# Attention in an fp32 block: the products of exponentials and V issued as one burst of four output strips a head

**Profile.** The page is one execution under the profiler, slowest core; times in us unless marked ns, Lnnn a source line. Parts: engine busy times, 40 slices in busy tenths (PEclk is TensorE's granted clock), DMA queues, the critical chain, the costliest instruction groups (busy, mean ns, idle before and its releaser), DMA issues. The chain is left out here.

```text
span 2181.4 us, 29882 instructions
## 1 busy us (share of the span) xinstructions
PE 1830.9 (84%) x8948; PEld 1148.3 (53%) x8948; DVE 1041.1 (48%) x2837; ACT 723.1 (33%) x1123; POOL 530.0 (24%) x610
## 2 busy tenths in 40 slices
PE   7979964779889689688787798887289999999997
PEld 3569732233334234233333343333179999999996
DVE  4577522646655456466366456643323333333332
ACT  1111111244334333323333334332044444444442
POOL 1150011211312502503324224041611122221222
PEclk9999996699898889889889889997589999999999
DMA  3520003132312522623425225131587777777872
GB/s 90 139 97 1 1 13 99 59 113 81 101 47 74 205 68 54 206 72 108 150 57 193 63 71 195 44 116 50 202 332 234 249 267 259 238 234 243 272 256 33
DMA packets 159455, 293.72 MB, mean 135 GB/s; under 512 B 31441, under 2 KB 135285, under 8 KB 152062
## 3 DMA queue, kind: packets, MB, share of 16 engines
q1 hardware_dynamic: 138182, 239.02, 33.4%
q0 software_dynamic: 21184, 53.69, 8.4%
HBM read 196.49 MB, written 95.77 MB: 134 GB/s over the span
## 5 line engine op out<-in xcount | busy, mean ns | idle before, releaser
L1237 DVE TENSOR_REDUCE mx<-ringR 128x1 f32<-128x512 f32 x512 | 336.4, 687 | 316.0 <-PE ringR L1724 313.5
L911 ACT ACTIVATE PT<-ringS 128x1024 f32<-128x1024 f32 x256 | 262.2, 1024 | 547.3 <-PE ringS L1735 547.2
L1749 PE MATMUL bankO<-PT,Va 128*32 128x512 f32 x1024 | 300.1, 668 | 56.5 <-DMA Qs<-qk_scratch 45.6
L1724 PE MATMUL ringR<-Ks,Qs 108*128 108x512 bf16 x512 | 214.9, 422 | 74.4 <-DVE mx L1237 46.5
L1483 DVE TENSOR_TENSOR Gl<-GF,Gh 128x512 fp32r<-128x512 f32 x171 | 118.3, 693 | 328.6 <-ACT Gh L1031 328.6
L1674 PE MATMUL ringS<-xn,wt 128*128 128x512 f32 x1026 | 265.6, 394 | 1.4 <-DVE xn L1474 1.4
L1724 PEld LDWEIGHTS ringR<-Ks,Qs 108*128 108x128 bf16 x512 | 50.9, 100 | 357.9 <-DVE mx L1237 153.7
L782 POOL DMA_INDIRECT out_y<-et,xg x76 | 123.1, 1620 | 475.7 <-DVE et L1498 458.3
L1026 ACT ACTIVATE GF<-ringS,b1s 128x512 f32<-128x512 f32 x171 | 117.9, 689 | 309.6 <-PE ringS L1676 307.7
L1674 PEld LDWEIGHTS ringS<-xn,wt 128*128 128x128 f32 x1026 | 186.5, 189 | 35.4 <-DVE xn L1474 1.8
L1735 PE MATMUL ringS<-Qs,Ks 111*128 111x512 bf16 x512 | 169.8, 416 | 0.0
(11 more groups left out here) (316 smaller groups left out, 3084.9 us busy)
## 6 DMA issues: line engine op xcount, KB each, us to landing
wt<-split_scratch SPq DMA_DIRECT2D x57, 1824.0 KB, 12.0
split_scratch<-rec SPq DMA_DIRECT2D x36, 608.0 KB, 4.6
Qs<-qk_scratch SPq DMA_DIRECT2D x192, 72.0 KB
xr<-slot_scratch SPq DMA_DIRECT2D x19, 704.0 KB, 5.6
qk_scratch<-prt SPq DMA_DIRECT2D x96, 126.0 KB
xg<-slot_scratch SPq DMA_DIRECT2D x19, 592.0 KB, 3.9
Ks<-qk_scratch SPq DMA_DIRECT2D x32, 216.0 KB
raw<-in_w SPq DMA_DIRECT2D x36, 144.0 KB, 3.0
```

Source lines behind the costliest of these rows:

```text
L911: act.activation(PT[:, h % 2, 2 * k:2 * k + 2, :], ST[k][:], ACT.Exp, scale=SCALE)\
L1237: v.tensor_reduce(mx[:, q, s, t:t + 1], R[t % 2][:], AX.X, ALU.max, negate=True).then_inc(S["smax"], 1)
L1724: mm(r[:], Qs[0:KROWS, h, t * 128:(t + 1) * 128], Ks[0:KROWS, h, :], start=True, stop=True)\
L1749: last = mm(OB[0][at:at + STRIP, :], Va[:, kt, h, :], PT[:, half, kt, :], start=(k == 0), stop=(k == 1))
```

**Old kernel.**

- time, median of three runs: 2193.36 us
- the profiled execution's own time: 2183.2 us
- its span: 2181.4 us
- PE (TensorE matmul) busy: 1830.9 us, 84%
- DVE (VectorE) busy: 1041.1 us, 48%
- ACT (ScalarE) busy: 723.1 us, 33%
- L1749, product of exponentials and V: 1024 records, busy 300.1 us, mean 668 ns
- L1237, row maxima: 512, busy 336.4 us, mean 687 ns
- L919, copy of the output bank, one of them: 0.59 us
- mean granted TensorE clock: 0.914

**Computes.**

```python
h = _modulate(_ln(x), sh_msa, sc_msa)
qkv = (h @ w_qkv + b_qkv).reshape(B, N, 3, nh, hd).transpose(2, 0, 3, 1, 4)
q, k, v = (qkv[0], qkv[1], qkv[2])
attn = jax.nn.softmax(jnp.einsum('bhqd,bhkd->bhqk', q, k) * hd ** (-0.5), axis=-1)
o = jnp.einsum('bhqk,bhkd->bhqd', attn, v).transpose(0, 2, 1, 3).reshape(B, N, C)
o = o @ w_proj + b_proj
x = x + g_msa[:, None, :] * o
...
moe = jnp.einsum('te,etc->tc', cw, eo).reshape(B, N, C)
return x + g_mlp[:, None, :] * moe
```

**Patch.** TensorE's burst at the start of a slot is left out (but for a sequence's first head). In the middle of the slot one burst now holds the second half of head h - 10 and the first half of head h - 9: four matmuls, or eight records, on the four strips of the bank, with the strips taken in the order 0, 64, 32, 96 (mirrored for odd heads). It waits for the exponentials of both halves, and for the copy of the head that used the strips before. ScalarE copies each head's 64 partitions by themselves, so there are twice as many copies of half the height, and the semaphore `avT` counts heads in place of pairs.

```diff
-            def av_out(i, p):
+            def av_out(i, h):
 
-                act.wait_ge(S["av_ps"], i * 32 + (4 * p + 4))
-                if p or not fixed(i, 0):
+                p, half = h // 2, h % 2
+                act.wait_ge(S["av_ps"], i * 32 + (2 * h + 2))
+                if half == 0 and (p or not fixed(i, 0)):
                     act.wait_ge(S["tok_ps"], i * 8 + p)
-                act.activation(oTh[:], OB[0][:], ACT.Copy).then_inc(S["avT"], 1)
+                act.activation(oTh[64 * half:64 * half + 64, :], OB[0][64 * half:64 * half + 64, :], ACT.Copy).then_inc(S["avT"], 1)
...
-            def m_av(i, h, k):
-
-                p, half = h // 2, h % 2
-                if h == 0 and k == 0:
-                    pe.wait_ge(S["v_sb"], i * NT + NT)
-                if half == 0 and k == 0 and (p or not fixed(i, 0)):
-                    pe.wait_ge(S["avT"], i * 8 + p)
-                pe.wait_ge(S["expd"], i * 32 + (2 * h + k + 1))
-                for kt in (2 * k, 2 * k + 1):
-                    at = 64 * half + STRIP * (kt % 2)
-                    last = mm(OB[0][at:at + STRIP, :], Va[:, kt, h, :], PT[:, half, kt, :], start=(k == 0), stop=(k == 1))
-                last.then_inc(S["av_ps"], 1)
+            def m_av(i, halves):
+
+                for h, k in halves:
+                    if h == 0 and k == 0:
+                        pe.wait_ge(S["v_sb"], i * NT + NT)
+                    if k == 0 and (h >= 2 or not fixed(i, 0)):
+                        pe.wait_ge(S["avT"], i * NH + (h - 1))
+                    pe.wait_ge(S["expd"], i * 32 + (2 * h + k + 1))
+                for n in range(2):
+                    for h, k in halves:
+                        kt, at = 2 * k + n, 64 * (h % 2) + STRIP * n
+                        last = mm(OB[0][at:at + STRIP, :], Va[:, kt, h, :], PT[:, h % 2, kt, :], start=(k == 0), stop=(k == 1))
+                        if n == 1:
+                            last.then_inc(S["av_ps"], 1)
+
+            def m_av_step(i, h):
+
+                m_av(i, ((h, 1), (h + 1, 0)) if h + 1 < NH else ((h, 1),))
...
-                wait_apart(pe, S["avT"], i * 8 + (p + 1))
+                wait_apart(pe, S["avT"], i * NH + (2 * p + 2))
...
-                    if av:
-                        m_av(*av, 0)
+                    if av and av[1] == 0:
+                        m_av(av[0], ((0, 0),))
                     m_scores(i, h, 0)
...
                     if av:
-                        m_av(*av, 1)
+                        m_av_step(*av)
                     m_scores(i, h, 2)
```

More of the change, by code:

```diff
@@ L957, in sequence @@
                         exps(*st, 1)
-                    if av and h % 2:
-                        av_out(av[0], av[1] // 2)
+                    if av:
+                        av_out(*av)
                     if h % 4 == 0 and (h or not first):
@@ L996, in _ @@
                     exps(NB - 1, h, 1)
-                if h % 2:
-                    av_out(NB - 1, (h - 2) // 2)
+                av_out(NB - 1, h - 2)
                 if h == 8:
@@ L1883, in _ @@
                     m_tok(NB - 1, (h - 3) // 2)
-                if h - 2 < NH:
-                    m_av(NB - 1, h - 2, 0)
                 if h < NH:
@@ L1888, in _ @@
                 if h - 2 < NH:
-                    m_av(NB - 1, h - 2, 1)
+                    m_av_step(NB - 1, h - 2)
                 if h < NH:
```

**Forecast.** In the attention TensorE is the busy engine, its in-order stream waiting for VectorE's row maxima and two DMA round trips. About 94 heads x 0.5 us = 47 us saved gives 2147 us, range 2105 to 2183.

**After the run.** The kernel now needs 1.4% more time.

The changed kernel takes 2223.43 us (median of four, 2218.33 to 2227.97) against 2191.68 us for the kernel before in the same session: ratio 1.0138, 95% interval 1.0093 to 1.0182. It is slower, by some 30 us. Each run further on is set against its own rounds of the kernel before, so its ratio counts, and not its time beside 2191.68 us. The profiled execution took 2221.1 us.

What follows compares the result with a forecast made beforehand.

Steps and rivals of the forecast that it cites:

- four strips run side by side: Merged burst of exponentials times V: if four strips stream together as two do, it costs about 1.0 to 1.1 us, not 1.96.
- the 0.9 us a head that was forecast: TensorE time a head gives back when the new burst replaces 1.96 us of bursts: about 0.9 us.
- The product whose 0.92 us served as that of full width: Full-width fp32 product of the same 512 columns, 2.76 / 3 = 0.92 us, taken to show a burst's two strips already run together.
- about 0.5 us a head would reach the end: Average saving per head after VectorE's other work, counted for about 94 heads: 47 us.
- The 0.6 us of a plain head: Plain head's period on TensorE: near 3.3 us in place of 3.9, 0.6 us saved, less where VectorE has other work.
- that for the row maxima: Next head's first score product must wait for VectorE's maxima, whose four reductions take 2.49 us.
- the extra evacuations fall on ScalarE, "which has room": 64 more copies of 0.6 us each go to ScalarE, said to have room for them.
- savings in heads 14, 15, 0 and 1 are lost in the DMA waits: Around sequence changes, savings only lengthen DMA waits of up to 6.8 and 10.1 us, leaving 12 heads in each of seven sequences.
- The other side: Strongest way to slower: only two strips stream at once, four take 1.96 us, lost spacing costs 0.3 us a head; slower 0.08.

**Why the prediction was wrong.**

**The forecast was 2147 us, faster by some 47; measured were 2223 us, slower by some 30.** The main cause of the loss is where ScalarE's new copies stand in its order of work: the change copies each head's output alone, so that a copy (0.58 us) now also stands, in every even slot, ahead of what empties the score banks for TensorE. With that copy moved behind the slot's other ScalarE work and nothing else changed, the kernel took 0.9955 of the time before (2188.45 against 2200.39 us); with it in front, 1.0138. The copies alone, put into the kernel before, cost 0.8% (2214.99 against 2194.91 us). It is not the only single edit that undoes the loss: with the burst of four strips at the slot's start, and the copies left in front, the kernel took 0.9917 of the time before. The copy behind and the burst at the start were not run together.

**That four strips run side by side was right.** Eight records took 1.06 us where four had taken 1.05 us, and the work at full clock in the attention fell by 122 us, from 846 to 724, about the 0.9 us a head that was forecast. (The product whose 0.92 us served as that of full width has 64 output columns, 96*64; nothing hangs on it.)

**That about 0.5 us a head would reach the end was wrong, even without the copies' cost.** With the copy moved back the gain was 0.5%, some 10 us, not 47. The 0.6 us of a plain head were not too high: from its first score product to the next head's, at full clock, head 3 fell from 7.48 to 6.51 us, head 10 from 4.73 to 3.97 and head 12 from 10.57 to 9.57. But head 11 rose from 10.80 to 11.82 us (11.31 with the copy moved back), and head 2 from 7.19 to 7.38. The forecast counted as a new wait only that for the row maxima. Two terms were left out or too small:

- The burst at a slot's start had covered the time in which the two score banks are emptied, by VectorE and by ScalarE (maxima, transposes, projections). With it gone TensorE idled for 198.5 us in front of the score products and the burst together, instead of 130.9; in front of score products alone ScalarE's part between 500 and 1400 us was 37.1 us, where it had been 2.7. With the burst of four strips at the slot's start that idle time was 180.0 us, and of it 25.4 us (between 500 and 1400 us) were waits for ScalarE's copy.
- The clock. Low-clock time in the attention rose from 283 to 494 us, which by the busy time at 1.2 GHz adds 88 us (98 to 186). So 122 us of work saved, less 71 us of idle time and less 88 us of clock, is 37 us lost in the profiled executions. Every duration in the forecast's sum is of a stretch at full clock.

**That the extra evacuations fall on ScalarE, "which has room", was the step that failed most.** Their size was right: 64 more copies made ScalarE 36.6 us busier (723.1 to 759.7). But the sum put them at nothing because ScalarE is busy for a third of the span, and that is no measure: what counts is what stands behind the copy in its stream. From the transpose of the maxima to the next score product it took 1.13 us before with a whole burst in between, 1.36 us after without one, and 0.88 us with the copy moved behind.

**That savings in heads 14, 15, 0 and 1 are lost in the DMA waits stands untested.** Both waits were as long after as before (38.0 and 38.4 us for the input, 35.9 and 34.2 us for Q and K), but the four heads together had not become shorter either (41.6 us before, 42.3 after, mean of the middle sequences).

**The other side was named with the wrong mechanism.** Two strips at a time and lost spacing were to give 2230 us. The time is near by luck: the strips ran four at a time, and of that rival only the lost spacing was real, as the 68 us of idle time more show.

**How much of the loss is the clock's own.** The clock's term is real: the changed kernel's head 3 took 6.51 us at full clock and 8.15 us with some 3.4 us of it at 1.2 GHz, with the same idle time. But it does not rule by itself: with the burst at the slot's start low-clock time was 441 us, and the kernel was faster than before. Useless work of 111 us at the slot's start left the ratio at 1.0133, with 55 us less idle time and 53 us less of the clock's term; since that work also waited 38.6 us for ScalarE's copy, it does not tell what each is worth. The Trainium skill, "TensorE: Matmul & The Clock Gate", section "A second HAM failure mode: psum-queue depth-cycling", tells of a kernel that cycles through PSUM banks and idles so often between groups of matmuls that the clock swings; this trace agrees in kind, 0.62 of full clock in a stretch of 40 us in which TensorE was still busy for 33.5 us.

**What stays open.** Through which wait the copy's place costs its 1.8% is shown only in part. TensorE's waits on ScalarE fall by 9 us in 900 when the copy is moved, all idle time in the attention by 12 us, and the rest stands in the clock's term; head 2, which passed at 0.56 to 0.67 of full clock in four of five sequences with the copy in front, and at such a clock in one of five with it behind, is such a place. That the short delays bring the clock down was not isolated. In the same way the copies in the kernel before show 37 us in the clock's term and 3 us of idle time. Each of these splits rests on one profiled execution, and that of the copies lay 35 us over that of before where the timed rounds differ by 0.8%, about 18 us.

**What to carry to other kernels.**

Before taking a burst out of an in-order stream, ask what it was covering: here it hid the emptying of the banks that the next matmul needs, and the merged burst at that place gained 0.8% where in the middle of the slot it lost 1.4%. An extra instruction on an engine with two thirds of its time free is priced by what is queued behind it, so it goes behind whatever frees a buffer for the bottleneck. And where TensorE's work shrinks but its waits don't, part of the saving can be paid back in clock, here 88 of 122 us; read the granted clock of the stage beside its busy time before counting full-clock microseconds.

**What the runs showed of the hardware.**

Four fp32 products of 512 columns on four 32-column strips take the time of two on two strips (1.06 against 1.05 us). Eight useless products of 128 columns issued strip by strip took 1.53 us, four of 256 columns with the strips in turn 1.06 us for the same columns; which of the differences makes the gap, size, order or the number of rows (128 and 96), was not tried. The same head took 6.51 us at full clock and 8.15 us with some 3.4 us of it at 1.2 GHz, 0.48 us for each us. And TensorE was at 1.2 GHz for 30 of 40 us in a stretch in which it was 84% busy (33.48 of 40) by its own records, which are longer at that clock; the longest idle time in the stretch was 3.42 us, and in the same stretch of the kernel before, at 1.2 GHz for 14 us, it was 3.02 us.
